# Shared products ahead of routing, two heads in 32 PSUM rows, and five early expert tiles

## What was changed

1. Only three groups of tokens are turned before the shared products; the other five are turned between the first chunks, and the router products of two groups each stand behind chunks 5 to 8. The routing steps of VectorE, which followed products 0 to 10, follow products 9 to 19.
2. Two heads' values lie side by side in 32 columns (16 each, the other half zero), and both heads accumulate into the same 32 PSUM rows. A batch fills one bank, which is copied once, turned back by four transposes instead of eight, and divided once.
3. Five tiles instead of two are begun in the last batch's chain, the first store too, and the expert weights are loaded in parts and earlier. The down products use other banks.

```diff
+AHEAD, ROUTED_BY = 3, 8
+PITCH = TILE // 2
+OG = NH // HG // 2
-LISTED = FULL_QUADS + 2
+LISTED = FULL_QUADS + 1
+EARLY = 5
-COUNT_FULL, LIST_FULL = 258, 278
-READY_AT, TURN_AT, GELU_AT = (306, 308), (310, 322), (311, 331)
+COUNT_FULL, LIST_FULL = 258, 262
+READY_AT = (285, 290, 298, 306, 310)
+TURN_AT = (292, 297, 302, 311, 322)
+GELU_AT = (293, 299, 303, 312, 331)
+STORE_AT = (312,)
-TURN_0, DIVIDE_0, TURN_1, DIVIDE_1 = BACK, BACK + 2, BACK + 3, BACK + 4
-TURN_OUT, COPY_OUT, OUT = BACK + 7, BACK + 9, BACK + 12
+TURN_BACK, DIVIDE = BACK + 7, BACK + 9
+TURN_OUT, COPY_OUT, OUT = BACK + 10, BACK + 11, BACK + 12
...
-        turn_rows(0)
-        pe.wait_ge(att_done, QT * (BATCH - 1))
-        for g in range(NG):
-            if g + 1 < NG:
-                turn_rows(g + 1)
-            route(g)
+        for g in range(AHEAD):
+            turn_rows(g)
...
+                n = 8 * g + c if isinstance(g, int) else NGM * 8
+                if n + AHEAD < NG:
+                    turn_rows(n + AHEAD)
+                if ROUTED_BY - NG // 2 < n <= ROUTED_BY:
+                    for r in range(2):
+                        route(2 * (n + NG // 2 - 1 - ROUTED_BY) + r)
...
-            if n == 0:
+            if n == ROUTED_BY + 1:
                 route_logits()
...
-            if n == 9:
+            if n == ROUTED_BY + 10:
                 route_slots()
...
-                last = nc.tensor.matmul(bank[4][TILE * j:TILE * j + TILE, 0:SEQ], v3[:, c % VRING, u, HG * k + j, :],
-                                        prT3[:, (HG * g + j) % PR, u, :], start=(u == 0), stop=(u == QT - 1))
+                last = nc.tensor.matmul(bank[4][TILE * j:TILE * j + TILE, SEQ * o:SEQ * o + SEQ], v3[:, c % VRING, u, TILE * (HG * k + j):TILE * (HG * k + j) + TILE],
+                                        prT3[:, (HG * g + j) % PR, u, :], start=(k == 0 and u == 0), stop=(k == NH // HG - 1 and u == QT - 1))
...
-            for g in range(NH // HG):
-                last = nc.tensor.transpose(bank[5][:, P * g:P * g + P], oTu[:, g, P * u:P * u + P], ident[:])
+            for u in range(QT):
+                for o in range(OG):
+                    last = nc.tensor.transpose(bank[5][:, SEQ * u + P * o:SEQ * u + P * o + P], oTu[:, e % 2, o, P * u:P * u + P], ident[:])
...
-            nc.scalar.activation(oTu[:, k, :], bank[4][:, 0:SEQ], ACT.Copy).then_inc(po_copied, 1)
+            nc.scalar.activation(oTu[:, c % 2].rearrange("p o t -> p (o t)"), bank[4][:], ACT.Copy).then_inc(po_copied, 1)
...
-        pipelined(pe, tile_step, TILES, 2, 4, 4, 3, begin=2)
+        pipelined(pe, tile_step, TILES, 2, XR, 4, 3, begin=EARLY)
```

More of the change, by code:

```diff
@@ L68 @@
 NO_TOKEN = 1 << 20
-W_OWN = 2 * I1 + I1 // P
-W_ALL = W_OWN + D
+W_MAIN = 2 * I1
+W_OWN = W_MAIN + I1 // P
+EARLY = 5
 EXP_LAG = 25
@@ L201, in _build @@
     rs = [sb(f"rs{k}", [P, NT])[:] for k in range(8)]
+    ln_tmp = rs[7]
     tile_rs = sb("tile_rs", [P, 3, E1])
@@ L238, in _build @@
     slope_col = sb("slope_col", [PARTS * NH, 1])
-    ARENA = 36880
+    ARENA = 36928
     arena = sb("arena", [P, ARENA])
@@ L305, in _build @@
     prT3 = carve([P, PR, QT, SEQ])
-    oTu = carve([P, NH // HG, SEQ])
-    rinv3 = carve([P, QT, NH])
+    oTu = carve([P, 2, OG, SEQ])
+    rinv3 = carve([P, QT * NH])
     o3 = carve([P, QT, D])
@@ L343, in _build @@
     used[0] = 0
-    w_all = carve([P, E1, W_ALL])
+    w_all = carve([P, E1, W_MAIN])
+    biases5 = carve([P, E1, I1 // P + D])
     w_own = alibi[:].rearrange("p h t -> p (h t)")[:, 0:4 * W_OWN].rearrange("p (a w) -> p a w", a=4)
@@ L513, in psum_T, with down_out @@
         return bank[0][:, 256 * p:256 * p + 256]
+    def down_out(p):
+        return bank[1 if p else 4][:, 0:D]
     def psum_V(p):
@@ L641, in _ @@
         sp.wait_ge(tables_in, 16)
+        for ring in range(2):
+            sp.wait_ge(st3_mm, NH * (BATCH - 3 + ring))
+            if ring:
+                sp.wait_ge(max_in[0], 16 * (BATCH // 2))
+            some = slice(E1 // 2 * ring, E1 // 2 * (ring + 1))
+            for n, name in enumerate(("w1", "w2")):
+                sp.dma_start(w_all[:, some, I1 * n:I1 * n + I1], t[name][:, some]).then_inc(tables_in, 16)
         sp.wait_ge(st3_mm, NH * (BATCH - 1))
[L643 to L646, removed]
+        sp.dma_start(biases5[:, :, 0:I1 // P], t["b1"]).then_inc(tables_in, 16)
+        sp.dma_start(biases5[:, :, I1 // P:I1 // P + D], t["b2"].partition_broadcast(P)).then_inc(tables_in, 16)
         def sorted_rows(j, p):
@@ L789, in _ @@
         pool.wait_ge(rows_set, 1)
-        nc.gpsimd.memset(v3.rearrange("p b u h d -> p (b u h d)"), 1.0).then_inc(rows_set, 1)
+        strip(nc.gpsimd.memset(v3.rearrange("p b u r -> p (b u r)"), 0.0))
+        halves = v3.rearrange("p b u (a r) -> p (b u a) r", a=2)[:, :, 0:NH // 2 * TILE].rearrange("p n (h d) -> p n h d", d=TILE)
+        nc.gpsimd.memset(halves[:, :, :, HD], 1.0).then_inc(rows_set, 1)
         def give_back(e):
@@ L883, in add5, with store @@
             nc.gpsimd.tensor_tensor(before_b[:], before_b[:], quad_sum[:, 2], ALU.add).then_inc(quad5, 1)
+        def store(j, p):
+            wait_apart(pool, (rj_done, j + 1))
+            nc.gpsimd.indirect_dma_start(out=out_rows, out_offset=bass.IndirectOffsetOnAxis(ap=xr[:, p, D + 1:D + 2].bitcast(U32), axis=0),
+                                         in_=rj[:, p % 2, :], in_offset=None, bounds_check=T - 1,
+                                         oob_is_err=False).then_inc(stored[p % 2], 16)
         for slot3 in range(FIRST_SLOT, LAST_SLOT):
@@ L901, in _ @@
                     send_sorted(q, k)
[L903 to L910, removed]
+            if slot3 in STORE_AT:
+                store(STORE_AT.index(slot3), STORE_AT.index(slot3))
+        pipelined(pool, store, TILES, 0, XR, XR, XR - 1, begin=len(STORE_AT))
     chain = [0]
@@ L1012, in _, with mean_squares @@
                 norm4(b - BATCH)
[L1013 to L1020, removed]
+        norm4(AHEAD)
+        def mean_squares():
+            dve.wait_ge(rstd_done, 2 * STATS_PARTS)
+            link(nc.vector.tensor_tensor(ln_tmp, mean_var[:, :, 1], rstd[:], ALU.mult))
+            link(nc.vector.tensor_tensor(ln_tmp, ln_tmp, rstd[:], ALU.mult))
+            nc.vector.tensor_scalar(r_rms, ln_tmp, RMS_EPS, None, ALU.add).then_inc(ms_done, 1)
         def highest(values, best, lo=0, n=NT):
@@ L1046, in ranks, with square_gates @@
             link(nc.vector.tensor_tensor(out, upto, totals, ALU.subtract))
[L1047 to L1053, removed]
+            link(nc.vector.tensor_tensor(out, out, bank[0][:, 0:256].rearrange("p (t e) -> p t e", e=E0), ALU.add))
+        def square_gates():
+            dve.wait_ge(w3_in, 128)
+            nc.vector.tensor_copy(bv_cols[:], bv[:].to_broadcast([P, P])).then_inc(bv_done, 1)
+            link(nc.vector.tensor_tensor(wg_all[:], wg_all[:], wg_all[:], ALU.mult))
+            nc.vector.tensor_reduce(inv_norm[:], wg_all[:], AX, ALU.add).then_inc(sq_done, 1)
         logits, rest, rank = rt[0], rt[1], rt[2]
@@ L1107, in between_products @@
         def between_products(n):
-            if n == 0:
+            if n + AHEAD + 1 < NG:
+                norm4(n + AHEAD + 1)
+            if n == NG - AHEAD - 1:
+                mean_squares()
+                square_gates()
+            if n == ROUTED_BY + 1:
                 route_logits()
-            if n == 1:
+            if n == ROUTED_BY + 2:
                 route_first()
-            if n == 2:
+            if n == ROUTED_BY + 3:
                 highest(rest, rs[3])
-            if n == 3:
+            if n == ROUTED_BY + 4:
                 route_second()
-            if n == 6:
+            if n == ROUTED_BY + 7:
                 totals_upto(count_mm)
-            if n == 7:
+            if n == ROUTED_BY + 8:
                 ranks(rank)
                 route_rank(0)
-            if n == 8:
+            if n == ROUTED_BY + 9:
                 route_rank(1)
                 route_weights()
-            if n == 9:
+            if n == ROUTED_BY + 10:
                 route_slots()
-            if n == 10:
+            if n == ROUTED_BY + 11:
                 gate_norms()
                 dve.wait_ge(alibi_done, 1)
-            if 16 <= n < 32:
-                h = 31 - n
+            for h in {24 + k: (15 - 2 * k, 14 - 2 * k) for k in range(NH // 2)}.get(n, ()):
                 nc.vector.tensor_scalar(alibi[:, h, :], alibi[:, 0, :], SLOPES[h], MAX_BIAS, ALU.mult, ALU.min)
@@ L1255, in max_parts_1, with divide @@
             nc.vector.tensor_tensor(max_part[:, :, 2, :], max_rest, max_part[:, :, 1, :], ALU.subtract).then_inc(max_parts_done, 1)
[L1257 to L1262, removed]
+        def divide(e):
+            sums = bank[5][:].rearrange("p (n d) -> p n d", d=PITCH)
+            dve.wait_ge(ob_tr, e + 1)
+            nc.vector.reciprocal(rinv3, sums[:, :, HD]).then_inc(rinv3_done, 1)
+            if e >= 1:
                 dve.wait_ge(oT3_tr, e)
```

(126 more changed lines are left out.)

16 lines of the change are left out of this document (8 added, 8 removed).

## The computation

```python
x = x + L0_attn(layernorm(x))     # 16 x 256 tokens of 128 channels
x = x + L0_ffn(layernorm(x))      # 8 experts, top 2, and shared experts
x = x + L1_attn(layernorm(x))     # 16 heads of 8 channels, a position bias
x = x + L1_ffn(layernorm(x))      # 8 experts, top 1
# L0_ffn
logits = rmsnorm(x) @ router_w.T;  topk_p, topk_i = top_k(softmax(logits), 2)
dispatch = first `capacity` tokens of each expert
eout   = (silu(xg @ rg) * (xg @ ru)) @ rd        # xg = x[dispatch]
routed = scatter_add(eout * weight)
shared = (silu(x @ sg) * (x @ su)) @ sd
# L1_attn, per batch and head
probs = softmax(q @ k.T * D**-0.5 + bias);  out = (probs @ v) @ out_proj
# L1_ffn
e = argmax(softmax((x @ w_red) @ wg_n.T))
out = (gelu(x @ w1[e] + b1[e]) @ w2[e] + b2[e]) * score
```

## Where the time went without the edit

| | us |
|---|---|
| time, median of 3 (lowest to highest) | 811.6 (807.75 to 815.43) |
| the profiled execution: time, span | 808.85, 807.1 |
| busy in the span: TensorE, VectorE, ScalarE, GpSimd | 742.9, 501.5, 410.1, 438.9 |
| turning a group of 512 tokens, and its router product, at the full clock | 0.49, 0.79 |
| TensorE busy in 400 to 500, 500 to 600, 600 to 700 | 95.25, 99.01, 96.02 |
| start of L2090 in two neighbouring listed tiles | 729.40, 731.29 |
| granted clock in 92 to 96, 96 to 100, 368 to 376, 710 to 720 | 0.50, 0.50, 0.57, 0.50 |
| TensorE idle before 368 (360 to 368) | 8.00 less 4.63 busy |

### Profiler output for the unedited kernel

How to read it: one execution, slowest core, us unless ns; L and a number is a source line. 1 busy time by engine, 2 the same in 40 slices (tenths; PEclk the granted TensorE clock), 3 DMA queues, 4 the chain that set the end, 5 groups by cost and what they waited for, 6 DMA issues and landing times.

```text
span 807.1 us, 17897 instructions
## 1 busy us (share of the span) xinstructions
PE 742.9 (92%) x5267; PEld 520.5 (64%) x5267; DVE 501.5 (62%) x1864; ACT 410.1 (51%) x1023; POOL 438.9 (54%) x739
## 2 busy tenths in 40 slices
PE   4898989999999999997899999999999999779993
PEld 3787836666677777646375566666566665469993
DVE  4898474342223332333778888998989884567771
ACT  2566342222223232223338778778787778447662
POOL 4411406777582243333437666878787754565553
PEclk9899699999999999998999999999999999859997
DMA  9999998111102423231434433333333402612220
GB/s 251 227 245 202 204 208 204 54 53 52 49 18 73 124 86 100 77 107 47 149 107 122 121 116 97 106 109 107 116 110 106 121 21 94 185 34 67 60 63 14
DMA packets 103629, 88.90 MB, mean 110 GB/s; under 512 B 8269, under 2 KB 93856, under 8 KB 101196
## 3 DMA queue, kind: packets, MB, share of 16 engines
q1 hardware_dynamic: 97132, 76.39, 38.9%
q0 software_dynamic: 5600, 11.16, 4.2%
q10 hardware_dynamic: 816, 0.39, 0.2%
HBM read 45.24 MB, written 42.25 MB: 108 GB/s over the span
## 4 chain that ended last, share of the span: by engine, by line
PE 73%; DVE 14%; issue 5%; POOL 3%; ACT 2%; DMA 1%; DVEq 1%; POOLq 0%; SPq 0%; ACTq 0%
PE bank L1821 10%; PE bank L1822 9%; PE bank L2005 7%; PE bank L1956 7%; PE bank L1984 6%; PE bank L1844 5%; PE bank L1873 4%; PE bank L2090 3%; PE bank L2103 3%; DVE rt L1237 3%; PE bank L1987 2%; PE bank L1897 2%; PE bank L1928 1%; PE bank L2017 1%; PE bank L1884 1%
## 5 line engine op out<-in xcount | busy, mean ns | idle before, releaser
L1561 ACT ACTIVATE arena<-bank 128x512 f32<-128x512 f32 x256 | 151.6, 596 | 36.4 <-PE bank L1984 17.1
L1141 DVE TENSOR_TENSOR arena<-arena,bank 128x320 f32<-128x320 f32 (+1 forms) x112 | 64.0, 572 | 152.4 <-ACT arena L1531 152.3
L1531 ACT ACTIVATE arena<-bank 128x320 f32<-128x320 f32 (+1 forms) x112 | 56.6, 506 | 170.4 <-PE bank L1822 170.4
L1237 DVE CUSTOM_DVE_ANT_0 rt<-bank,alibi 128x256 f32<-128x256 f32 x288 | 109.3, 420 | 16.3 <-PE bank L1956 13.2
L1984 PE MATMUL bank<-arena 105*128 105x256 bf16 x512 | 103.5, 274 | 3.1 <-ACT arena L1561 2.8
L1956 PE MATMUL bank<-arena 96*128 96x256 bf16 (+1 forms) x512 | 99.7, 276 | 6.0 <-DVE arena L1237 4.4
L1821 PE MATMUL bank<-arena 128*128 128x320 f32 (+1 forms) x224 | 98.9, 524 | 2.0 <-DVE arena L1141 2.0
L858 POOL TENSOR_TENSOR arena<-arena 128x234 f32<-128x234 f32 (+2 forms) x192 | 84.0, 474 | 20.3 <-ACT arena L1561 20.3
L1822 PE MATMUL bank<-arena 128*128 128x320 f32 (+1 forms) x224 | 94.8, 505 | 0.0
L734 POOL DMA_INDIRECT xg_rows<-arena,slot x64 | 61.8, 966 | 46.4 <-DVE slot L1099 27.2
L1232 DVE TENSOR_REDUCE arena<-bank 128x2 f32<-128x512 f32 x112 | 76.4, 688 | 15.3 <-PE bank L1956 14.6
(11 more groups left out here) (289 smaller groups left out, 1432.5 us busy)
## 6 DMA issues: line engine op xcount, KB each, us to landing
sorted_rows<-empty_row SPq DMA_DIRECT2D x1, 16896.0 KB, 107.2
arena<-qk_parts SPq DMA_DIRECT2D x60, 192.0 KB
qk_parts<-arena SPq DMA_DIRECT2D x16, 384.0 KB, 2.7
back_rows<-empty_row SPq DMA_DIRECT2D x1, 4096.0 KB, 33.3
arena<-back_rows SPq DMA_DIRECT2D x16, 256.0 KB, 2.7
arena<-in_w SPq DMA_DIRECT2D x2, 2048.0 KB, 11.3
arena<-qk_parts SPq DMA_DIRECT2D x30, 128.0 KB
xg_rows<-empty_row SPq DMA_DIRECT2D x1, 2600.0 KB, 22.0
```

What stands on the lines that cost most here:

```text
L1141: nc.vector.tensor_tensor(out, sil[:, k, 0:out.shape[1]], bank[4 + k][:, 0:out.shape[1]], ALU.mult).then_inc(hid_done, 1)
L1237: last = nc.vector.tensor_tensor_reduce(biased[n % 2 * QT + u], bank[n % 2][:, SEQ * u:SEQ * u + SEQ], alibi[:, h, P * (1 - u):P * (1 - u) ...
L1561: nc.scalar.activation(prT3[:, n % PR].rearrange("p k t -> p (k t)"), bank[2 + n % 2][:], ACT.Exp).then_inc(exp3_done, 1)
```

## Measured

New time over old: 1.0064, so slower.

| | before | after |
|---|---|---|
| median of 20 runs (lowest to highest), us | 812.59 (807.75 to 815.91) | 817.32 (813.48 to 820.35) |
| ratio after to before, 95% interval | | 1.0064 (1.0049 to 1.0080) |
| the profiled execution: time, span, us | 808.85, 807.1 | 816.71, 814.7 |
| share of the chain of waits: TensorE, GpSimd | 73%, 3% | 49%, 19% |

The change makes the kernel slower by 0.64%, about 5 us. In one of the experiments (routing one product earlier) three of ten executions, the traced one of 819.95 us among them, count as slow, and its ratio leaves them out.

What follows compares the result with a forecast made beforehand. The prediction took TensorE to bound the kernel in all three places, unless something else then ends last. Plus 9, minus 7 and minus 4.5 summed to minus 2.5, so 809 us, range 797 to 819.

Steps and rivals of the forecast that it cites:

- late-routing term: Shared products: routing follows product 18, not 9; TensorE waits about 12 us, experts start 7 later, low clock 2: plus 9.
- 64 transposes fewer are 7 us, mostly on the path: Second attention, two heads in 32 rows: 64 fewer transposes at 0.11 us, one copy and division a batch: minus 7 us.
- the early tiles' gain of 4.5 us: Tail: three tiles fewer behind the list at 1.89 us are 5.7, less delay in the last batch's chain: minus 4.5 us.

## Review

### Why the prediction was wrong on the direction

The forecast was 809 us, 2.5 us less, from three terms: 9 us lost by late routing, 7 us gained by fewer transposes, 4.5 us gained by early tiles. Measured were 817.32 against 812.59 us, a ratio of 1.0064 (1.0049 to 1.0080).

- Main cause: the routing steps stand nine products later, so the scatter of tokens to the experts (64 indirect DMAs, 81 us) begins at 149.4 us in place of 125.2, and TensorE, which used to find the tokens ready, stands still for 8.56 us and runs at half clock for some 8 more. With the slots one product earlier, and so ahead of a down product of 7.14 us, and the router products packed behind chunks 5 to 7, the wait was 1.0 us and the kernel took 810.65 us, ratio 0.9983 (0.9959 to 1.0006). With the slots one product earlier and nothing else the wait was 1.3 us, but the times spread from 806.73 to 821.15 us, ratio 0.9993 (0.9957 to 1.0029). With the first part undone and the rest kept the kernel took 812.65 us, 1.0018 (0.9993 to 1.0043).
- The late-routing term (9 us lost: a wait of 12 us, an expert start 7 us later, and 2 us for a low clock) was right in its mechanism and near in its size, in part by luck, since its misses offset each other. The wait was 8.56 us, as the tokens came at 235.3 (forecast 237) and TensorE at 226.7 (forecast 224). The first expert started 5.1 us later, not 7, and 3.1 us more were lost from there to the first batch of the second attention, not 2: 8.2 us together. In the whole time undoing the first part gave back 3.7 us by the ratios, since the old order, in the trace with the new other parts, was itself slowed by a low clock ahead of the first shared product.
- The step that failed first: "64 transposes fewer are 7 us, mostly on the path". From the first to the sixteenth batch 1.0 us was gained (261.8 to 260.8). TensorE was busy 95 to 99% of this stage, and I read that as one engine setting the pace. In the first three pairs of batches it does: 24 transposes fewer, 2.6 us at 0.11 each, brought 2.0. Behind them GpSimd also sends sorted tokens, four in every second batch, and its queue shares in the pace: with the output bias added to 8 of 128 channels only, 0.51 us a batch less on GpSimd, two batches took 35.6 us for 36.1, and with two small operations more on GpSimd, 1.4 us a batch, 38.2. Here the change lost 1.1 us in three pairs (107.2 to 108.3). With every turn back done twice the stage took 264.9 us, 3.1 us more than before the change though no more transposes stood in it, so something else in the change costs about 3 us here. What it is, is not settled.
- The step that failed second: the early tiles' gain of 4.5 us. Three more tiles in the last batch's chain lengthened it by 4.6 us (21.1 to 25.7 from the end of the last weighing by the values to the sorted list), where a cost of about 1.2 was in the sum, and the shorter tail behind the list gave back 3.7 of its 5.7, since the tiles there came at 1.98 us in place of 1.93 and waited for stores. Net loss 0.9 us. Taking the three tiles out again made the changed kernel slower (821.7 us), so they are worth having there; what spoilt the tail is the slower tile. What made it slower was not tried.

In the two traces the sum is 8.2 lost, 1.5 gained up to the last weighing and 0.9 lost behind it: 7.6 us. The two gains that were to pay for the wait, 11.5 us, came to 0.6, and the wait stayed.

### What to carry to other kernels

Before work is put ahead of a step that feeds a long side queue, add up that queue from its first to its last instruction and compare it with the main engine's work that is left behind the step: here the tokens were ready 88.5 us after VectorE took up product 18 (146.8 to 235.3), and TensorE had 79.9 us of products left (to 226.7). A small shift can clear a large block that stands in between: one product earlier took the slots past a down product of 7.14 us. A main engine that is busy 99% can still share the pace with a second queue; a few tenths of a microsecond added to each and taken off show how much of a saving will come through.

### What was not expected of the hardware

TensorE's granted clock was at the lower level while the engine was busy by the profile without a gap: 0.50 from 84 to 100 us, with 8.00 of 8 us busy and the weight loads too, in the kernel with the first part (shared products ahead of routing) undone, and 0.50 from 104 to 112 us, again with 8.00 of 8 us busy, in the kernel with the slots one product earlier and the router products packed. In the latter TensorE had stood still for no more than 0.28 us at a time from 91 us until the clock fell at 103. Much the same products ran at 1.00 throughout 80 to 120 us in the trace of the changed kernel, which had idle times of up to 1.7 us there. What decides it the runs don't show. The executions of one kernel (the slots one product earlier and nothing else) lay up to 14 us apart (806.73 to 821.15), with a mean granted clock of 0.975 in the fastest and 0.957 in the slowest.
